# A layer norm split in two, idle matmuls in TensorE's pauses, and three shifts in GpSimd's and TensorE's order

## The chip, the cores and the metric

The kernel runs on one core of one Trainium2 chip. The metric is device microseconds of one execution. TensorE (PE) multiplies, VectorE (DVE) and ScalarE (ACT) work on tiles and evict PSUM, GpSimd (POOL) does small vector work, SyncE (SP) issues nearly all DMAs. All of it is one program with one stream of instructions for each engine; the engines meet only at semaphores.

## The reference, cut to what matters

The input x is [2, 1024, 128]. Six stages follow each other, each with a layer norm ahead of it and a residual add behind it:

```python
x = x + 0.5 * L0_ffn(layernorm(x))     # stage 0: 8 experts, top 2, then the top 512 tokens of each expert
x = x + L0_attn(layernorm(x), keys, values)   # stage 1: 16 heads of 8, 512 keys, relu on q, k, v
x = x + 0.5 * L0_ffn(layernorm(x))     # stage 2
x = x + 0.5 * L1_ffn(layernorm(x))     # stage 3: 8 experts of 128x128, top 2
x = x + L1_attn(layernorm(x), ...)     # stage 4: 16 heads of 8, q and k normed over 128, causal, 1024 keys
x = x + 0.5 * L1_ffn(layernorm(x))     # stage 5
```

The attention is the exact softmax: `softmax(q @ k.T / sqrt(8)) @ v` for each head, in stage 4 with the keys behind the query masked. The expert sum of stages 3 and 5 is `sum over the 2 chosen experts of gate * (x @ We[e] + be[e])`.

## The kernel before, in words

x stands in SBUF as 16 tiles of 128 tokens (8 for each batch) and is updated in place. For each stage VectorE norms the tiles into `XN` (`moments` takes the statistics of four tiles, `normalise_tiles` the aggregate, an inverse square root in 12 small instructions, and the scaling of each tile), TensorE transposes them (`transpose_x`, 4 tiles to a PSUM bank), and ScalarE copies them to `XT`.

**Stages 3 and 5** (`ffn1`). The gates are 16 matmuls with 8 columns. VectorE works out the two experts, then adds for each tile n the 8 experts' outputs from PSUM, 8 instructions (line 1287, semaphore `comb`), and for each four tiles the biases (`add_chunk`, line 1259, semaphore `xadd`). After the last of them stage 3 calls `layernorm(4)` for all 16 tiles.

**Attention** (stages 1 and 4). Head-wise attention with 8 numbers a head would leave TensorE's rows empty, and one bf16 product is not exact enough. So q and k are each split into three bf16 parts (`split` on VectorE for the first chunk, `split_piece` on GpSimd for the others: 4 instructions each for q and k), written to DRAM, and read back as 72 rows of part pairs (`unstack_q`, `stack_q` and the like, on SP). A chunk is 512 tokens; there are four. A *unit* is one chunk of queries and four heads; there are 16 units in an attention. For each unit:

- steps **M**: scores with the queries on partitions (line 890, with a mask in line 893), and VectorE takes their row maxima (line 1388). These results pass through a ring of four PSUM banks.
- GpSimd negates the maxima and splits them into three bf16 parts (`max_parts`, lines 523 to 527).
- step **T**: TensorE transposes the parts (line 902), ScalarE copies them (line 1050), and SP writes them as three more rows, the *shift rows*, under the 72 rows of q (line 330). They subtract the maximum within the next matmul.
- steps **E**: scores with the keys on partitions (line 923), ScalarE's exp (line 1041). On the diagonal GpSimd zeroes the masked corner (line 590), except in units 14 and 15, where TensorE adds a mask.
- steps **V**: four matmuls with the values and ones (line 943). ScalarE evicts the unit's result (**O**), SP gathers the heads with DMAs, and VectorE divides (**F**).

One list, `attention_plan`, sets the order of all steps; each engine walks it and does what is its own. The M of later units are spread between the E of the current one, 17 steps ahead in stage 4. The list also places: R, an eighth of GpSimd's split of chunk 2 or 3 (so that a split stands between the masks); Q, the transposes and scaling ahead of such a split; N and S, norms of q and k; Y, the projection of the first batch (`project`, line 866). In stage 4 the units go through chunk 0, chunk 1, chunk 3, chunk 2, so that the last units have only four groups of keys.

**Idle matmuls.** `keep_clock` issues bf16 matmuls of 512 columns into a bank nobody reads (line 664). Before the change only `ffn0` has them, 20 in each call.

**Start of stage 4.** In program order TensorE transposes a half of x, projects it to q, k and v (line 813), does the same with the second half, then transposes the normed q and k of chunks 0 and 1 (line 847), then begins with M. VectorE takes the statistics of q and k of the first half, norms them, scales chunk 0 (line 1321), splits it (lines 1303 to 1306), and norms and scales chunk 1. SP writes the parts, reads them back and loads them: `scratch`, `stack_q`, `stack_k`.

## Time and profile before

The median of 3 runs is 821.26 us (820.06 to 821.94). The execution that was profiled took 819.04 us; its span from the first to the last instruction is 817.3 us, so 1.7 us lie around it.

| engine | busy us | share of the span |
|---|---|---|
| TensorE | 701.0 | 86% |
| VectorE | 620.3 | 76% |
| ScalarE | 408.3 | 50% |
| GpSimd | 144.5 | 18% |

TensorE's mean granted clock is 0.863 of full speed. It is granted at full speed or at half, so about a quarter of the span passes at half speed, and a matmul that waits for nothing counts as busy for twice as long there. A high share of busy time thus does not say that TensorE does much. Stage 0 ends at about 56 us, stage 1 at 296, stage 2 at 344, stage 3 at 401, stage 4 at 756.

### The profile page before, as it was taken

What the parts mean: (1) busy time and instruction counts of PE and PEld (TensorE: products, weight loads), DVE (VectorE), ACT (ScalarE), POOL (GpSimd) and SP (SyncE); (2) the same over time, 40 slices, a digit from 0 to 9 for tenths busy, and PEclk for the clock granted to TensorE, in tenths of its full rate; (3) what the DMA queues carried; (4) which work ended last, traced back from release to release, by engine and by line L of the source; (5) the groups of instructions that cost most, each with busy time, mean ns of one, the idle gap of its engine ahead of it and who ended that gap; (6) DMA issues with size and microseconds to landing.
All of it is one profiled execution on the core that took longest, in us unless ns stands there. A gap on an engine that the chain in (4) does not pass through costs nothing.

```text
span 817.3 us, 11920 instructions
## 1 busy us (share of the span) xinstructions
PE 701.0 (86%) x3819; PEld 285.2 (35%) x3819; DVE 620.3 (76%) x1626; ACT 408.3 (50%) x819; POOL 144.5 (18%) x454
## 2 busy tenths in 40 slices
PE   5885999999999759889382988999999999895995
PEld 4331222223332143444152532333333343333542
DVE  7674888998988356779965976878889874506798
ACT  4722288887888714120060245267777778661100
POOL 1004212120211000000003245512222223510000
PEclk9895599999999968879786587689999999877798
DMA  4123032210000000000006411243100000000001
GB/s 133 28 56 96 20 83 65 65 29 14 15 15 13 10 7 1 12 1 0 0 1 160 115 44 46 78 102 85 38 9 8 8 8 8 16 13 8 1 0 52
DMA packets 17344, 29.91 MB, mean 37 GB/s; under 512 B 5097, under 2 KB 13561, under 8 KB 16121
## 3 DMA queue, kind: packets, MB, share of 16 engines
q1 hardware_dynamic: 17186, 29.03, 13.9%
q8 instruction: 30, 0.49, 0.3%
q14 instruction: 32, 0.26, 0.1%
q10 hardware_dynamic: 96, 0.13, 0.1%
HBM read 18.25 MB, written 6.16 MB: 30 GB/s over the span
## 4 chain that ended last, share of the span: by engine, by line
PE 57%; DVE 26%; DMA 5%; issue 5%; ACT 3%; POOL 2%; SPq 1%; ACTq 0%; DVEq 0%; POOLq 0%
PE PS L943 15%; PE PS L890 14%; PE PS L923 14%; DVE X L1287 7%; DVE MX L1388 4%; ACT PR L1041 2%; DVE XD L1432 2%; DVE st L1120 2%; PE PS L813 2%; PE PS L893 2%; PE PS L761 1%; DVE XN L1130 1%; SPq L330 1%; DMA QSA<-KSB 1%; PE PS L635 1%
## 5 line engine op out<-in xcount | busy, mean ns | idle before, releaser
L1388 DVE TENSOR_REDUCE MX<-PS 128x1 f32<-128x512 f32 (+3 forms) x560 | 341.9, 668 | 88.9 <-PE PS L890 44.1
L1041 ACT ACTIVATE PR<-PS 128x512 f32<-128x512 f32 (+3 forms) x640 | 301.2, 539 | 126.4 <-PE PS L923 114.2
L890 PE MATMUL PS<-KSB,QSA 72*128 72x512 bf16 (+3 forms) x640 | 228.4, 387 | 15.9 <-issue 7.1
L923 PE MATMUL PS<-QSA,KSB 75*128 75x512 bf16 (+3 forms) x640 | 221.5, 368 | 6.8 <-ACT PR L1041 4.9
L943 PE MATMUL PS<-PR,V 128*16 128x512 f32 (+3 forms) x1280 | 157.4, 561 | 8.8 <-POOL PR L590 4.3
L923 PEld LDWEIGHTS PS<-QSA,KSB 75*128 75x128 bf16 x640 | 61.5, 101 | 187.1 <-ACT PR L1041 126.5
L890 PEld LDWEIGHTS PS<-KSB,QSA 72*128 72x128 bf16 x640 | 66.5, 104 | 77.0 <-DVE MX L1388 25.3
L590 POOL TENSOR_SCALAR_AFFINE_SELECT PR<-PR 128x128 f32<-128x128 f32 x224 | 62.8, 293 | 141.9 <-ACT PR L1041 137.0
L1287 DVE SCALAR_TENSOR_TENSOR X<-PS,SEL,X 128x128 f32<-128x128 f32 x256 | 71.3, 344 | 3.3 <-PE PS L761 1.4
L761 PE MATMUL PS<-We,XD 128*128 128x512 f32 x128 | 66.4, 652 | 4.2 <-DVE X L1287 4.1
L970 ACT ACTIVATE XD<-PS 128x512 f32<-128x512 f32 x24 | 17.7, 764 | 99.0 <-PE PS L607 96.7
L893 PE MATMUL PS<-maskb,identb 128*128 128x128 bf16 x256 | 56.7, 246 | 0.0
L607 PE MATMUL PS<-ident,XN 128*128 128x128 f32 x96 | 22.0, 381 | 28.8 <-DVE XN L1130 28.8
L1050 ACT ACTIVATE KSB<-PS 12x512 bf16<-12x512 bf16 x32 | 18.7, 584 | 50.3 <-PE PS L902 49.6
L943 PEld LDWEIGHTS PS<-PR,V 128*16 128x16 f32 x1280 | 22.8, 95 | 56.7 <-issue 24.5
L1259 DVE SCALAR_TENSOR_TENSOR X<-PS,X 128x512 f32<-128x512 f32 x20 | 13.7, 687 | 32.7 <-PE PS L866 27.8
L761 PEld LDWEIGHTS PS<-We,XD 128*128 128x128 f32 x128 | 24.0, 204 | 38.3 <-issue 21.0
L523 POOL TENSOR_SCALAR MR<-MX 128x16 f32<-128x16 f32 x32 | 8.1, 252 | 163.9 <-issue 93.4
L1432 DVE RECIPROCAL XD<-XD 128x128 f32<-128x128 f32 x20 | 18.9, 946 | 18.3 <-DMA XD<-OG 18.2
L893 PEld LDWEIGHTS PS<-maskb,identb 128*128 128x128 bf16 x256 | 28.7, 112 | 11.8 <-issue 3.0
L566 POOL CAST XD<-XN 128x512 bf16<-128x512 f32 x3 | 1.8, 609 | 172.4 <-DVE XN L1321 172.4
L607 PEld LDWEIGHTS PS<-ident,XN 128*128 128x128 f32 x96 | 15.1, 168 | 38.5 <-DVE XN L1130 33.2
(189 smaller groups left out, 607.9 us busy)
## 6 DMA issues: line engine op xcount, KB each, us to landing
QSA<-scr_q SPq DMA_DIRECT2D x18, 384.0 KB
KSB<-scr_k SPq DMA_DIRECT2D x12, 384.0 KB
XD<-OG SPq DMA_DIRECT2D x124, 32.0 KB
scr_q<-XD SPq DMA_DIRECT2D x24, 128.0 KB, 2.4
QSA<-scr_q SPq DMA_DIRECT2D x12, 192.0 KB
scr_k<-XN SPq DMA_DIRECT2D x12, 128.0 KB, 2.4
KSB<-scr_k SPq DMA_DIRECT2D x6, 192.0 KB
X<-in_L_attn_queries SPq DMA_DIRECT2D x2, 512.0 KB, 3.8
```

The costliest lines, as they stand in the source:

```text
L590: pool.affine_select(out=blk, in_=blk, compare_op=ALU.is_ge, fill=0.0, base=0, pattern=[[1, P]], channel_multiplier=-1).then_inc(sm("pmask ...
L607: pe.transpose(bank(q % 2)[:, (n % 4) * P:(n % 4 + 1) * P], XN[:, n, :], ident[:, :])\
L761: mm = pe.matmul(expert_bank(n, a), XT[:, n * P:(n + 1) * P], We[:, 4 * a:4 * a + 4, :].rearrange("p e o -> p (e o)"), start=True, stop=True)
L890: mm = pe.matmul(dst[:, o:o + w], QS[0:SHIFT_ROW, 2 * b + c, 4 * g + i, s0:s0 + P], KSof(b, t0)[0:SHIFT_ROW, 4 * g + i, tl:tl + w], start= ...
L893: mm = pe.matmul(dst[:, o + w - P:o + w], identb[:, :], maskb[:, :], start=False, stop=True)
L923: mm = pe.matmul(score_bank(n)[:, 0:CH - off], KSof(b, tt * P)[0:ROWS, 4 * g + i, tl:tl + P], QS[0:ROWS, 2 * b + c, 4 * g + i, off:CH], st ...
L943: pe.matmul(bank(6)[32 * i:32 * i + 2 * DH, off:CH], Vof(b, tt)[:, 4 * g + i, :], PR[:, pv % NSLOT, off:CH], start=k2 == 0, stop=k2 == len ...
L1041: act.activation(PR[:, n % NSLOT, off:CH], score_bank(n)[:, 0:CH - off], ACT.Exp)\
L1050: act.activation(MT[:, u % 2, :], bank(at % 4)[0:12, 0:CH // 2].bitcast(BF16), ACT.Copy)\
L1287: ins = dve.scalar_tensor_tensor(out=X[:, n, :], in0=expert_bank(n, e // 4)[:, (e % 4) * D:(e % 4 + 1) * D], scalar=SEL[:, n, e:e + 1], in ...
L1388: dve.tensor_reduce(MX[:, u % 2, t0 // CH, st, i0:i0 + nh], bank(m % 4)[:, 0:nh * w].rearrange("p (i t) -> p i t", i=nh), AX, ALU.max)\
L1432: link(dve.reciprocal(DEN[:, cols], DEN[:, cols]))
```

## The change

1. `ffn1(3)`: behind the sum of tile 13, VectorE takes the statistics of chunks 0 and 1 and norms tiles 0 to 7. Only then it sums tiles 14 and 15. The call of `layernorm(4)` goes. The norm of tiles 8 to 15 is moved into `attention(1, 4)`, behind `prepare(0)`, that is behind the first split.
2. TensorE's order at the start of stage 4 follows: first half, transposes of chunk 0's q and k, then the second half, then chunk 1's. Banks are chosen anew (`xt_bank`, `qkv_bank`) and chunk 0's k parts get a place of their own (`PARTS_K0`).
3. Idle matmuls, 184 more: ahead of transposes, behind gates, between waits for a DMA or a split, and ahead of the last T of either attention.
4. `R` steps: an eighth of a split after every third M, 22 M long, where it was after each of 8 M.
5. `T` of unit 15 stands two E later, with 5 idle matmuls ahead of it. GpSimd's `max_parts(15)` moves from behind the last M to the first E of unit 14.

TensorE at the start of stage 4. `ident,XN` is the transpose of x, `PR,XD` the projection to q, k, v, `ident,QSA` the transpose of q and k, `onesb,identb` an idle matmul, `KSB,QSA` the first M. Before:

```order
L761 MATMUL PS<-We,XD 128x512 x6
L607 MATMUL PS<-ident,XN 128x128 x8
L813 MATMUL PS<-PR,XD 128x384 x8
L607 MATMUL PS<-ident,XN 128x128 x8
L813 MATMUL PS<-PR,XD 128x384 x8
L847 MATMUL PS<-ident,QSA 128x128 x16
L890 MATMUL PS<-KSB,QSA 128x128
```

After:

```order
L775 MATMUL PS<-We,XD 128x512 x6
L609 MATMUL PS<-onesb,identb 128x512 x28
L622 MATMUL PS<-ident,XN 128x128 x8
L862 MATMUL PS<-PR,XD 128x384 x8
L835 MATMUL PS<-ident,QSA 128x128 x8
L609 MATMUL PS<-onesb,identb 128x512 x34
L622 MATMUL PS<-ident,XN 128x128 x8
L862 MATMUL PS<-PR,XD 128x384 x8
L609 MATMUL PS<-onesb,identb 128x512 x4
L835 MATMUL PS<-ident,QSA 128x128 x8
L609 MATMUL PS<-onesb,identb 128x512 x12
L926 MATMUL PS<-KSB,QSA 128x128
```

The second half's projection has moved behind chunk 0's q and k. Of the 78 idle matmuls 34 stand between these two, and 16 behind the second projection, ahead of the first M.

GpSimd in units 2 to 4 of stage 4. `PR<-PR` is a mask, `MR<-MX` the start of a `max_parts`, the rows with `XN` and `XD` are pieces of a split. Before, from the start of chunk 3's split:

```order
L566 CAST XD<-XN 128x512
L590 AFFINE_SELECT PR<-PR 128x128
L568 TENSOR_TENSOR XN<-XN,XD 128x512
L590 AFFINE_SELECT PR<-PR 128x128
L570 CAST XD<-XN 128x512
L523 TENSOR_SCALAR MR<-MX 128x16
```

After, the same place:

```order
L575 CAST XD<-XN 128x512
L599 AFFINE_SELECT PR<-PR 128x128
L532 TENSOR_SCALAR MR<-MX 128x16
L533 CAST MP<-MR 128x4x4
L534 TENSOR_TENSOR MR<-MR,MP 128x16
L535 CAST MP<-MR 128x4x4
L536 TENSOR_TENSOR MP<-MR,MP 128x4x4
L577 TENSOR_TENSOR XN<-XN,XD 128x512
L599 AFFINE_SELECT PR<-PR 128x128 x2
L579 CAST XD<-XN 128x512
```

Two pieces have moved from ahead of the unit's `max_parts` to behind it. In chunk 2's split the pieces stand up to seven masks apart.

GpSimd's last rows: `max_parts(15)` among the last masks. Before:

```order
L590 AFFINE_SELECT PR<-PR 128x128 x12
L523 TENSOR_SCALAR MR<-MX 128x16
L524 CAST MP<-MR 128x4x4
L525 TENSOR_TENSOR MR<-MR,MP 128x16
L526 CAST MP<-MR 128x4x4
L527 TENSOR_TENSOR MP<-MR,MP 128x4x4
L590 AFFINE_SELECT PR<-PR 128x128 x16
```

After:

```order
L599 AFFINE_SELECT PR<-PR 128x128 x28
L532 TENSOR_SCALAR MR<-MX 128x16
L533 CAST MP<-MR 128x4x4
L534 TENSOR_TENSOR MR<-MR,MP 128x16
L535 CAST MP<-MR 128x4x4
L536 TENSOR_TENSOR MP<-MR,MP 128x4x4
```

The 16 masks of unit 13 no longer wait for the last maximum.

The diff, cut to its core (bank numbers in the copies left out):

```diff
-            if causal and u in (4, 5) and 1 <= n < 9:
-                ring.append(("R", u - 2, n - 1))
+            if causal and u in (4, 5) and n % 3 == 1 and n < 24:
+                ring.append(("R", u - 2, n // 3))
...
-                if causal and u == len(units) - 2 and (k, i) == (1, 1):
+                if causal and u == len(units) - 2 and (k, i) == (1, 3):
                     steps.append(("T", u + 1))
...
+        PARTS_K0 = DEN[:, 0:3 * CH // 2].bitcast(BF16).rearrange("p (q c) -> p q c", q=3)
+        def xt_bank(k, q):
+            return bank((2, 6, 2, 3)[q] if k == 4 else q % 2)
+        def qkv_bank(n):
+            return bank((6, 7, 0, 1)[n % 4] if n < J else 4 + n % 4)
...
     # GpSimd
-                elif step[0] == "M" and step[1] == last_unit and step[2] == max_items(...)[-1]:
+                elif step == ("E", last_unit - 1, 0, 0):
                     max_parts(1, last_unit)
...
     # TensorE, ffn0
+                if k != 0:
+                    keep_clock(34)
                 transpose_x(k, 0)
     # TensorE, ffn1
+                if k == 3:
+                    keep_clock(17)
                 transpose_x(k, 0)
                 gates(k, Wg1, 0)
+                keep_clock(4, 6)
                 transpose_x(k, 1)
     # TensorE, attention
                 for half in range(2):
+                    if a == 1:
+                        pe.wait_ge(sm("comb3"), NT if half == 1 else NT - 2)
+                        pe.wait_ge(sm("xadd3"), NCH if half == 1 else NCH - 1)
+                        if half == 0:
+                            keep_clock(28, 6)
                     transpose_x(k, half)
...
                     for n in range(half * J, (half + 1) * J):
+                        if n == 2:
+                            pe.wait_ge(sm("comb3"), NT - 1)
...
+                    if half == 0:
+                        pe.wait_ge(sm("v1"), 2 * J)
+                        transpose_qk(0)
+                        keep_clock(10, 6)
+                        for split in range(2):
+                            pe.wait_ge(sm("parts1"), split + 1)
+                            keep_clock(12, 6)
+                if a == 1:
+                    keep_clock(4, 2)
+                    transpose_qk(1)
+                    for landed in ("scr1_0", "scr1_1", "qstack1_0"):
+                        pe.wait_ge(sm(landed), 16 * 3)
+                        keep_clock(4, 0)
                 if a == 0:
+                    keep_clock(6, 6)
+                    pe.wait_ge(sm("parts0"), 1)
+                    keep_clock(6, 6)
+                    pe.wait_ge(sm("scr0_0"), 16 * 3)
+                    keep_clock(8, 6)
                     pe.wait_ge(sm("k0_stack"), 16 * 3)
-                if a == 1:
-                    transpose_qk(0)
-                    transpose_qk(1)
...
                     elif step[0] == "T":
                         u = step[1]
+                        if u == len(units) - 1:
+                            ring_freed(m - 3)
+                            keep_clock(5, m % 4)
                         pe.wait_ge(sm(f"mp{a}"), u + 1)
...
                 if a == 1:
+                    keep_clock(8, 0)
+                    for piece in range(1, FP):
+                        pe.wait_ge(sm("ctx"), FP * (NCH - 1) + piece)
+                        keep_clock(3, 0)
                     project(B - 1)
...
     # VectorE, ffn1, behind the sum of tile n
+                        if k == 3 and n == 13:
+                            dve.wait_ge(sm(f"xadd{k}"), 2)
+                            moments(0)
+                            moments(1)
+                            normalise_tiles(k + 1, 0, J)
                 add_chunk(k, 1.0, NCH - 1)
-                dve.wait_ge(sm(f"xadd{k}"), NCH)
-                if k == 3:
-                    layernorm(k + 1)
     # VectorE, attention
                     prepare(0)
+                    dve.wait_ge(sm("xadd3"), NCH)
+                    moments(2)
+                    moments(3)
+                    normalise_tiles(k, J, NT)
                     normalise(1)
                     scale(1)
```

## Rows read from the trace of the kernel before

**Rows 1.** The page: granted clock of TensorE in 40 slices of 20.4 us, in tenths.
```profile
PEclk9895599999999968879786587689999999877798
```

**Rows 2.** The page: the chain that ended last, its shares by engine.
```profile
PE 57%; DVE 26%; DMA 5%; issue 5%; ACT 3%; POOL 2%; SPq 1%; ACTq 0%; DVEq 0%; POOLq 0%
```

**Rows 3.** Stretches: length, busy us (instructions) of each engine, clock, DMA share, GB/s.
```profile
98.00:104.00 6.00, 6.00 (x27) 1.50 (x29) 3.63 (x7) 3.19 (x7) 4.61 (x9) 0.63 0.00 0
...
446.00:470.00 24.00, 23.63 (x123) 13.20 (x121) 23.27 (x66) 4.81 (x9) 4.93 (x18) 0.50 0.56 131
...
492.00:502.00 10.00, 8.04 (x40) 2.77 (x39) 3.74 (x7) 4.77 (x11) 7.19 (x16) 0.51 0.30 82
...
520.00:539.00 19.00, 18.99 (x78) 5.99 (x79) 13.35 (x23) 6.05 (x13) 6.65 (x17) 0.50 0.55 133
...
710.00:726.00 16.00, 13.57 (x70) 3.54 (x70) 1.45 (x3) 8.08 (x21) 4.85 (x19) 0.50 0.07 16
728.00:742.00 14.00, 12.47 (x102) 7.13 (x98) 5.03 (x26) 7.38 (x22) 0.00 (x0) 1.00 0.05 11
```

**Rows 4.** Timeline of VectorE and TensorE, 395 to 446: start, duration, instruction.
```profile
396.46 4.08 DVE L1287 SCALAR_TENSOR_TENSOR X<-PS,SEL,X 128x128 f32<-128x128 f32 x13
...
401.37 3.19 DVE L1120 BATCH_NORM_STATS2 st<-X 128x6 f32<-128x128 f32 x16
...
408.31 4.19 DVE L1130 TENSOR_SCALAR XN<-X,mvb,rsb 128x128 f32<-128x128 f32 x16
...
412.16 7.52 PE L813 MATMUL PS<-PR,XD 128*128 128x384 f32 x16 [1.18 <-ACT XD L970]
...
422.22 5.43 PE L813 MATMUL PS<-PR,XD 128*128 128x384 f32 x16 [1.66 <-ACT XD L970]
...
424.38 2.14 DVE L1348 TENSOR_SCALAR QSA<-QSA,mvb,rsb 128x128 f32<-128x128 f32 x8
...
433.46 0.69 DVE L1306 TENSOR_TENSOR XN<-XN 128x512 bf16<-128x512 f32 x1
...
445.41 0.26 PE L890 MATMUL PS<-KSB,QSA 72*128 72x128 bf16 x1 [7.06 <-issue]
```

**Rows 5.** Waits from 484 to 541: us in total, times, longest.
```profile
DVE MX L1388 <- PE PS L890: 8.6, 8, 3.3
DVE MX L1388 <- PE PS L893: 6.7, 7, 2.3
...
PE PS L943 <- POOL PR L590: 3.7, 3, 2.0
```

**Rows 6.** Groups from 484 to 541: busy, mean ns, idle before.
```profile
L568 POOL TENSOR_TENSOR XN<-XN,XD 128x512 f32<-128x512 f32 x2 | 2.3, 1154 | 0.0
```

**Rows 7.** Timeline of GpSimd, TensorE and SyncE, 709 to 738.
```profile
709.21 0.25 POOL L523 TENSOR_SCALAR MR<-MX 128x16 f32<-128x16 f32 x1 [1.96 <-DVE MX L1388]
...
710.73 1.89 POOL L590 TENSOR_SCALAR_AFFINE_SELECT PR<-PR 128x128 f32<-128x128 f32 x7
...
711.99 1.91 PE L943 MATMUL PS<-PR,V 128*16 128x512 f32 x8 [1.94 <-issue]
...
724.94 0.75 SPq L330 DMA_DIRECT2D QSA<-KSB  x1
...
729.68 0.38 PE L923 MATMUL PS<-QSA,KSB 75*128 75x512 bf16 x1
...
734.07 4.08 PE L866 MATMUL PS<-Wo,XD 128*128 128x128 f32 x16
```

**Rows 8.** The chain from 744: start, us, what.
```profile
744.16 2.66 DMA XD<-OG
```

**Rows 9.** Timeline of TensorE: gates at full and half clock, idle matmuls.
```profile
288.51 2.15 PE L613 MATMUL PS<-Wg,XD 128*128 128x8 f32 x16 [2.68 <-ACT XD L970]
...
302.60 3.45 PE L613 MATMUL PS<-Wg,XD 128*128 128x8 f32 x16
...
314.98 1.68 PE L664 MATMUL PS<-onesb,identb 128*128 128x512 bf16 x7
```

More of the change, by code:

```diff
@@ L596, in _, with keep_clock @@
         def _(pe):
+            def keep_clock(times, spare=1):
+                for _ in range(times):
+                    pe.matmul(bank(spare), identb[:, :], onesb[:, :].unsqueeze(1).to_broadcast([P, CH // P, P]),
+                              start=True, stop=True)
             def transpose_x(k, half):
@@ L659, in count_tokens @@
                     mm.then_inc(sm(f"cnt{k}"), 1)
-                def keep_clock(times):
-                    for _ in range(times):
-                        pe.matmul(bank(1), identb[:, :], onesb[:, :].unsqueeze(1).to_broadcast([P, CH // P, P]),
-                                  start=True, stop=True)
                 keep_clock(3)
@@ L849, in transpose_qk @@
                         m += 1
+                for half in range(2):
+                    if a == 1:
[3 more added lines that the diff above has]
+                            keep_clock(28, 6)
+                    transpose_x(k, half)
+                    pe.wait_ge(sm("xt"), NCH * k + 2 * half + 2)
+                    if a == 0:
+                        for c in range(2 * half, 2 * half + 2):
+                            if c >= 2:
+                                pe.wait_ge(sm("qf0"), c - 1)
+                            pe.matmul(bank(4 + c % 2), WT[:, 0, :], XT[:, c * CH:(c + 1) * CH], start=True, stop=True)\
+                                .then_inc(sm("qp0"), 1)
+                        continue
+                    if half == 0:
+                        pe.wait_ge(sm("a1_in"), 16 * 3)
+                        pe.wait_ge(sm("wqkv_in"), 16)
+                    for n in range(half * J, (half + 1) * J):
+                        if n == 2:
+                            pe.wait_ge(sm("comb3"), NT - 1)
+                        if n >= 4:
+                            pe.wait_ge(sm("v1"), 2 * (n - 3))
+                        pe.matmul(qkv_bank(n)[:, 0:3 * D], XT[:, n * P:(n + 1) * P], Wqkv,
+                                  start=True, stop=True).then_inc(sm("qkvp"), 1)
+                    if half == 0:
+                        pe.wait_ge(sm("v1"), 2 * J)
[4 more added lines that the diff above has]
+                            keep_clock(12, 6)
@@ L855, in project @@
+                KSof = (lambda b, t0: KS0) if a == 0 else (lambda b, t0: KS1[:, 2 * b + t0 // CH])
+                Vof = (lambda b, tt: V0[:, tt]) if a == 0 else (lambda b, tt: V1[:, b * J + tt])
+                n = 0
+                pv = 0
+                diags = 0
                 def project(b):
```

47 lines of the change are left out of this document (11 added, 36 removed).

## The prediction

> **What bounds the kernel now.** I read the clock slices first [rows 1]: 10 or so of 40 slices stand well under full speed, at the seams between stages and in the first half of stage 4. TensorE has two granted levels, 1.2 and 2.4 GHz; 5 is the lower. Next the chain's shares [rows 2]: TensorE 57%, VectorE 26%, the DMAs 5%. Then the stretches [rows 3], which tell where the lower clock costs time. From 446 to 470 it does not: VectorE is busy 23.27 of 24 us with the maxima, so TensorE's 23.63 busy us at half clock lie beside it. From 492 to 502 and from 520 to 539 it does: TensorE is busy 8.04 of 10 and 18.99 of 19 us, VectorE only 3.74 and 13.35. From 710 to 726 neither VectorE (1.45) nor ScalarE (8.08) fills the time, TensorE's 13.57 do. Last the waits [rows 5] and the timelines [rows 4, 7] at the edited places: the reader is to see there who comes last.
>
> The sum is made against the profiled execution, 819.04 us with 1.7 us around its span. The median of the three runs, 821.26, is 2.2 us above it; I add these at the end.
>
> **Gates behind idle matmuls (stages 2, 3, 5).** The gates of a second half lie on the chain: norm, transposes, gates, choice of experts. They took 3.45 us at half clock where a first half's took 2.15 at full [rows 9]. So each of three stages can win 1.3 us, 3.9 in all. The transposes win nothing, they follow the norm's tiles. The idle matmuls cost 0.24 us each at full clock (1.68 for 7) [rows 9]: the 34 and 17 fill pauses in which VectorE ends the attention or norms the first half, the 4 come ahead of a wait for the second half. Between the last idle matmul and these gates there are still a pause and 8 transposes, and the clock fell in just such places before. I take half: 2.0; bounds 0 and 3.9.
>
> **Start of stage 1.** 20 idle matmuls (4.8 us) lie under the DMA round trip. The first maxima stay VectorE's. Only 98 to 104, where TensorE is busy 6.00 and VectorE 3.63 [rows 3], could win, 2.4 us at most, and the clock must hold through 20 us of thin work for it. I take 0.3; bounds 0 and 2.4. The 5 ahead of stage 1's last T wait for GpSimd anyway: nothing.
>
> **Start of stage 4.** This is a chain, so I lay the new one beside the old [rows 4].
> - Old: sums of tiles 14 and 15 and the add until 401.37, statistics 3.19, aggregates and inverse root until 408.31, scaling. The projection starts 3.85 us after the scaling does (412.16), takes 7.52; scaling of q and k 424.38 to 426.52; last split ends 434.15; first M 445.41, waiting for the loads.
> - New: from 396.5, statistics of 8 tiles 1.6, aggregates and root 3.1 (3.75 for 16, less half the aggregates), so scaling starts at 401.2. The projection starts at 401.2 + 3.9 = 405.1. 28 idle matmuls last until 396.5 + 6.7 = 403.2, ahead of 8 transposes: no more than 0.3 late. The clock is full here, as in the old second half: 5.43. It ends at 410.8. VectorE has the two sums and the add (4.9) behind the scaling (2.1): free at 408.2. The statistics of q and k, 16 of about 0.25, until 412.3; aggregates and root 3.75; scaling 2.14: 418.2, that is 8.3 earlier than 426.5. Transposes, scaling and split took 7.6 us: last split at 425.8.
> - Behind it, what was in front: statistics, root: 4.7, so the second half's scaling starts at 430.5, its projection at 434.4. TensorE has idle matmuls until about 430 and then a pause and transposes. With 5.43 at full clock it ends at 439.8; then 4 idle, 8 transposes of about 1.0, and 12 idle, 4.8 in all: first M at 444.6. With the old first half's 7.52 it is 446.7.
> So 8.3 us won turn into 0.8, because the second projection now ends the chain. Before, the loads did: M began 11.3 us after the last split, which would now be 437.1. GpSimd's split of chunk 1 starts about 3 us later than now and still ends ahead of the first T, some 11 us behind the first M. I take 1.0 with a quicker first M; bounds −8 (projection and all 50 idle matmuls at half clock) and +2.
>
> **Splits three maxima apart.** GpSimd's split is 4 casts and 4 subtractions, the latter 1.15 us each [rows 6]. Before, 8 pieces stood within 8 M; TensorE waited 3.7 us for masks behind them, and VectorE idled 15.3 us for TensorE's M from 484 to 541 (8.6 + 6.7) [rows 5]. Now two pieces less stand ahead of a unit's `max_parts` and masks wait for one piece at a time. The work stays; the waits are spread. If the clock holds too, 520 to 539 can shrink from 19 to VectorE's 13.35, and 492 to 502 by 3. Bounds 0 and 12 (most of the idle 15.3). The DMA that writes and reads the parts is issued later, but its chunks are needed three units on. I take 5: 2.5 from GpSimd's waits, 2.5 from the clock in part of the two stretches.
>
> **Last shift rows.** Masks of unit 13 started at 710.73 behind `max_parts(15)`, which started at 709.21 and waited for the last maximum; V started at 711.99 [rows 7]. Moved behind, 1.5 us go. The clock fell to half right at this pause and came back after 16 us [rows 3]. At full clock ScalarE's 8.08 busy us go at the pace of 728 to 742: 7.38 in 14 less the projection's 4.08, so 10.9 us instead of 16: 5.1 won. Against it: 5 idle matmuls, 1.2, and T later. Now the shift row is issued at 724.94, is done issuing at 725.69 and lands, by the 2.66 us of another small load [rows 8], at 728.35, where E of unit 15 begins at 729.68 [rows 7]: 1.3 us of slack. T comes two E and a V later, some 1.8, and the E behind it are faster: a new wait of about 1.5. 1.5 + 5.1 − 1.2 − 1.5 = 3.9. At half clock it is 1.5 − 2.4 − 1.5 = −2.4. Bounds −2.4 and 6.6. By the Trainium skill ("DMA: Bandwidth & Descriptors", fixed setup and completion) a small DMA costs about 2.0 us, which would leave 4.6 instead of 3.9.
>
> The 17 idle matmuls ahead of the last projection lie under VectorE's divisions: nothing.
>
> **Sum.** 2.0 + 0.3 + 1.0 + 5.0 + 3.9 = 12.2; 819.04 − 12.2 = 806.8, and with the 2.2 to the median 809.
>
> **Rivals.**
> 1. *The clock falls as now.* For it: it fell before gates that followed transposes, and stood at half for 24 us in which TensorE counts 23.63 busy [rows 3]. Then gates 0, stage 1's start 0, first M at 446.7 (−1.3), splits 2.5, end 0 (the mask wait goes, idle matmuls eat it): 1.2 won, 820. With the end's masks quick enough to keep that one stretch, 817; I put the case at 818.5. By the Trainium skill ("TensorE: Matmul & The Clock Gate", Part 4: PE-mode transpose) transposes do not bring TensorE to full speed; by this rule idle matmuls ahead of transposes carry nothing over them. The gates at half clock behind 8 transposes agree.
> 2. *Splits end too late.* The last piece of chunk 2's split stands 8 steps ahead of the scaling that overwrites its source (before: 53 steps). If GpSimd is behind there, VectorE waits, and the unit's maxima with it: up to the 5 us I count. 814.
> 3. *The last rows end the chain.* T late at half clock, −2.4 for 3.9: 815.3.
> 4. *Slower: the second projection takes the place of the loads.* Its place: between the first split and the first M. If it runs at half clock whole, its 16 passes at about 0.64 take 10.2 instead of 5.43, and the 16 idle matmuls behind it 0.2 more each, 3.4: first M at 452.8, 7.4 later than now. GpSimd's split of chunk 1 then ends with the first T, and its loads come later too. With the clock low there it is so at the gates (0) and the end (−2.4) as well, and 2.5 remain from the splits: −7.4 − 2.4 + 2.5 = 7.3 lost, 828.5. It decides from a first M behind about 450. Against it: before, the clock came up within the first projection, which started as cold.
>
> **Chances.** Forecast 55%, rival 1 20%, rival 2 9%, rival 3 8%, rival 4 8%. The forecast's own range is 803 to 815: the gates' 1.9 and the splits' 5 either way. All together 801 to 820 leaves rival 4 and a little of the forecast's low end out. About 0.2% (1.6 us) is what a measurement of this kernel can tell from no change. Of rival 1 a half lies within it, the rest is faster but for a little. Faster 82%, same 9%, slower 9%.
>
> **What would show it.** The gates of the second half near 2.2 us in stages 2, 3, 5. The last split near 426 and the first M between 443 and 447; the second projection 5.4 to 7.5 long and starting near 434. VectorE's idle time between the second and fifth shift rows half of 15.3. No stretch at half clock behind the last M, and the first V of unit 13 without `max_parts` ahead of its masks. Wrong would be: a first M behind 450; a wait of VectorE for GpSimd at chunk 3's scaling; an E of unit 15 that waits over 3 us for its row; half clock from 520 to 539 as before.

## The result and the profile after

The changed kernel takes 812.26 us in the median (809.58 to 819.89, 11 runs), the kernel before, run beside it, 821.26 (818.39 to 828.87, 11 runs). The ratio is 0.9915, with a 95% interval from 0.9892 to 0.9938: 7.0 us faster, give or take 1.9, where the medians lie 9.0 apart. Ratios leave out executions more than 1.5% above the quickest of their kernel; medians don't. The profiled execution took 812.26 us, its span is 810.5 against 817.3, so 6.8 us went between the two traces. Those 6.8 are followed first. The experiments then show which of them belong to the change and which to this one execution.

The page of the changed kernel: the granted clock in 40 slices, now of 20.3 us, and the chain's shares by engine. They answer to [rows 1, 2].

```profile
PEclk9896599999999998969988656779999999989898
...
PE 60%; DVE 28%; issue 4%; ACT 3%; DMA 2%; POOL 1%; SPq 1%; ACTq 0%; DVEq 0%; POOLq 0%
```

The mean granted clock rose from 0.863 to 0.896. Slices 35 and 36, in the end of stage 4, once 8 and 7, are 9 and 8. The first half of stage 4 (slices 22 to 27) looks no better: 8 6 5 6 7 7 where 6 5 8 7 6 8 stood. The DMA's share of the chain fell from 5% to 2%.

Stretches of the changed kernel, answering to [rows 3], with the same columns; the last two are shifted to the same work.

```profile
98.00:104.00 6.00, 6.00 (x28) 1.53 (x30) 3.89 (x7) 3.33 (x7) 4.63 (x9) 0.66 0.00 0
446.00:470.00 24.00, 23.06 (x116) 10.37 (x117) 22.05 (x65) 5.43 (x11) 8.50 (x23) 0.59 0.52 124
492.00:502.00 10.00, 10.00 (x50) 3.13 (x48) 5.12 (x11) 6.14 (x13) 4.68 (x13) 0.50 0.06 14
520.00:539.00 19.00, 19.00 (x90) 6.74 (x91) 13.45 (x23) 8.47 (x18) 7.03 (x15) 0.59 0.53 133
706.80:722.80 16.00, 14.12 (x92) 4.50 (x91) 3.37 (x7) 10.71 (x27) 5.49 (x21) 0.79 0.07 17
723.20:737.20 14.00, 12.53 (x102) 7.14 (x98) 5.01 (x26) 7.62 (x23) 0.00 (x0) 1.00 0.04 11
```

The two stretches that I wanted from the splits, 492 to 502 and 520 to 539, still stand at half clock or nearly. Half clock from 520 to 539 was one of the signs that I had named for being wrong. The stretch behind the last M rose from 0.50 to 0.79.

The start of stage 4 in the changed kernel, VectorE and TensorE, answering to [rows 4].

```profile
394.91 1.64 DVE L1163 BATCH_NORM_STATS2 st<-X 128x6 f32<-128x128 f32 x8
...
395.14 6.20 PE L609 MATMUL PS<-onesb,identb 128*128 128x512 bf16 x28 [0.90 <-DVE X L1302]
...
401.88 4.09 DVE L1330 SCALAR_TENSOR_TENSOR X<-PS,SEL,X 128x128 f32<-128x128 f32 x13
403.88 5.43 PE L862 MATMUL PS<-PR,XD 128*128 128x384 f32 x16 [1.66 <-ACT XD L1013]
414.00 2.14 DVE L1392 TENSOR_SCALAR QSA<-QSA,mvb,rsb 128x128 f32<-128x128 f32 x8
...
422.94 0.69 DVE L1353 TENSOR_TENSOR XD<-XN,XD 128x512 bf16<-128x512 f32 x1
...
432.18 7.61 PE L862 MATMUL PS<-PR,XD 128*128 128x384 f32 x16 [1.18 <-ACT XD L1013]
439.62 1.03 PE L609 MATMUL PS<-onesb,identb 128*128 128x512 bf16 x4
440.49 1.04 PE L835 MATMUL PS<-ident,QSA 128*128 128x128 f32 x8
441.36 2.75 PE L609 MATMUL PS<-onesb,identb 128*128 128x512 bf16 x12
443.95 0.22 PE L926 MATMUL PS<-KSB,QSA 72*128 72x128 bf16 x1
```

The scaling of q and k ends at 416.1 instead of 426.5, as worked out, and nearly all of it is given back: the second projection ends the chain, and 16 idle matmuls stand behind it. The first M is 1.46 us earlier than before, and 1.54 of that came from stage 2:

The kernel before and then the changed kernel, TensorE in stage 2, the experts' second matmuls of the first tokens (lines 717 and 718, now 728 and 729).

```profile
324.51 2.08 PE L717 MATMUL PS<-KSB,W 128*128 128x512 f32 x2
326.38 1.67 PE L718 MATMUL PS<-KSB,W 128*128 128x512 f32 x2
```
```profile
324.53 1.12 PE L728 MATMUL PS<-KSB,W 128*128 128x512 f32 x2
325.49 1.02 PE L729 MATMUL PS<-KSB,W 128*128 128x512 f32 x2
```

So the gain is booked, each number a difference of the same instruction's start in the two traces: 1.54 us at these four matmuls of stage 2, −0.08 from there to the first M, 0.68 to the second T of stage 4, −0.57 and −0.36 from there to unit 12's eviction, 3.55 from there to unit 14's eviction, 1.99 behind it, of which 1.5 are the second half's gates of stage 5. Together 6.75 of the 6.8. Stage 1 is the same to 0.03 us once its first maxima run.

The gates of stages 2, 3 (the second halves) and 5 in the changed kernel:

```profile
302.61 3.45 PE L628 MATMUL PS<-Wg,XD 128*128 128x8 f32 x16
...
349.07 3.45 PE L628 MATMUL PS<-Wg,XD 128*128 128x8 f32 x16
...
758.26 1.92 PE L628 MATMUL PS<-Wg,XD 128*128 128x8 f32 x16
```

The first half's gates of stage 3, behind 17 idle matmuls and 8 transposes, did run at full clock:

```profile
336.65 3.83 PE L609 MATMUL PS<-onesb,identb 128*128 128x512 bf16 x17
340.32 1.04 PE L622 MATMUL PS<-ident,XN 128*128 128x128 f32 x8
341.70 1.92 PE L628 MATMUL PS<-Wg,XD 128*128 128x8 f32 x16 [0.34 <-ACT XD L1013]
```

They took 3.42 before, at a granted clock of 0.5 from 341.3 on. All eight profiles with these idle matmuls have 1.9 there, and the five others that are read 3.4. It buys nothing: the second half's transposes wait for the norm.

And its end of stage 4, answering to [rows 7]:

```profile
708.90 1.05 PE L982 MATMUL PS<-PR,V 128*16 128x512 f32 x8
...
714.98 0.25 POOL L532 TENSOR_SCALAR MR<-MX 128x16 f32<-128x16 f32 x1
...
722.53 0.75 SPq L339 DMA_DIRECT2D QSA<-KSB  x1
...
724.91 0.38 PE L962 MATMUL PS<-QSA,KSB 75*128 75x512 bf16 x1
```

The first V of unit 13 runs at full clock and waits for no `max_parts`. The shift row is issued at 722.53, and the first E of unit 15 runs 2.38 us later with no wait in front of it.

### The profile page after: what moved, and what is told of

Read it like the earlier page. It is cut to its first block, busy times and chain, and to the rows that moved or that the text cites. A ratio compares the mean times of both kernels' runs of the same rounds, so it can differ in the third digit from the quotient of the medians.

```text
span 810.5 us, 12302 instructions
## 1 busy us (share of the span) xinstructions
PE 735.2 (91%) x4003; PEld 294.6 (36%) x4003; DVE 621.4 (77%) x1638; ACT 408.6 (50%) x819; POOL 145.7 (18%) x454
## 4 chain that ended last, share of the span: by engine, by line
PE 60%; DVE 28%; issue 4%; ACT 3%; DMA 2%; POOL 1%; SPq 1%; ACTq 0%; DVEq 0%; POOLq 0%
PE PS L982 16%; PE PS L962 15%; PE PS L926 14%; DVE X L1330 6%; DVE MX L1436 6%; PE PS L609 2%; ACT PR L1084 2%; PE PS L862 2%; DVE st L1163 1%; DVE XD L1480 1%; PE PS L775 1%; DVE XN L1173 1%; PE PS L929 1%; PE PS L650 1%; PE PS L622 1%
## 5 line engine op out<-in xcount | busy, mean ns | idle before, releaser
L1436 DVE TENSOR_REDUCE MX<-PS 128x1 f32<-128x512 f32 (+3 forms) x560 | 341.3, 668 | 84.3 <-PE PS L926 44.0
L926 PEld LDWEIGHTS PS<-KSB,QSA 72*128 72x128 bf16 x640 | 65.4, 103 | 67.2 <-DVE MX L1436 30.5
L609 PE MATMUL PS<-onesb,identb 128*128 128x512 bf16 x224 | 55.4, 396 | 5.0 <-DVE XD L1482 3.8
L1093 ACT ACTIVATE KSB<-PS 12x512 bf16<-12x512 bf16 x32 | 18.7, 585 | 36.7 <-PE PS L941 36.0
L1302 DVE SCALAR_TENSOR_TENSOR X<-PS,X 128x512 f32<-128x512 f32 x20 | 13.7, 687 | 29.0 <-PE PS L902 24.1
L609 PEld LDWEIGHTS PS<-onesb,identb 128*128 128x128 bf16 x224 | 21.6, 101 | 34.1 <-DVE XD L1482 5.8
```

Source lines behind the costliest of these rows:

```text
L609: pe.matmul(bank(spare), identb[:, :], onesb[:, :].unsqueeze(1).to_broadcast([P, CH // P, P]), start=True, stop=True)
L926: mm = pe.matmul(dst[:, o:o + w], QS[0:SHIFT_ROW, 2 * b + c, 4 * g + i, s0:s0 + P], KSof(b, t0)[0:SHIFT_ROW, 4 * g + i, tl:tl + w], start= ...
L1093: act.activation(MT[:, u % 2, :], bank(at % 4)[0:12, 0:CH // 2].bitcast(BF16), ACT.Copy)\
L1436: dve.tensor_reduce(MX[:, u % 2, t0 // CH, st, i0:i0 + nh], bank(m % 4)[:, 0:nh * w].rearrange("p (i t) -> p i t", i=nh), AX, ALU.max)\
```

## The experiments

Eleven kernels ran, one of them twice, each in five rounds against the kernel before. Gains in us are worked out from the ratios, with 820 us. Two stretches are read in all their profiles. *The maxima*: from ScalarE's copy of the shift rows of unit 1 to that of unit 6, 98.54 us in the kernel before. *The end*: from the eviction of unit 12 to that of unit 14, 23.05 us. Half-clock time is worked out from a row as 2 × (1 − clock) × length; the clock has two digits, so it is known to about 1 us in the maxima.

### The parts alone

**e1_splits**, the spread of the splits alone:

```diff
-            if causal and u in (4, 5) and 1 <= n < 9:
-                ring.append(("R", u - 2, n - 1))
+            if causal and u in (4, 5) and n % 3 == 1 and n < 24:
+                ring.append(("R", u - 2, n // 3))
```

> The kernel before with one part of the change: the eighths of GpSimd's splits of chunks 3 and 2 stand three maxima apart. Theory A (from the two traces: between the first M and unit 12 nothing was won in the end): 0, that is 820 to 822 against the kernel before, span 816.5 to 818; the idle time of VectorE between the second and the fifth shift rows stays within 2 us of 15.3, and half clock from 520 to 539 stays. Rival B (my forecast's term, hidden in the changed kernel by something else that cost as much): 3 to 5 us faster by itself, the stretch from 480.67 to 543.77 (second to fifth row in the trace before, 63.1 us) shorter by as much.

Measured: 821.01 us (814.08 to 829.34), ratio 0.9974, interval 0.9943 to 1.0005. The ratio gives 2.1 us, which the interval doesn't tell from nothing nor from 4; by the medians it is 0.5 slower. Its profiled execution, 829.34, is its longest. It isn't in the ratio nor in the table below, and is used only where said.

**e2_end**, the last shift rows alone, without idle matmuls:

```diff
-                if causal and u == len(units) - 2 and (k, i) == (1, 1):
+                if causal and u == len(units) - 2 and (k, i) == (1, 3):
...
-                elif step[0] == "M" and step[1] == last_unit and step[2] == max_items(...)[-1]:
+                elif step == ("E", last_unit - 1, 0, 0):
                     max_parts(1, last_unit)
```

> The kernel before with the last shift rows later (T of unit 15 two E later, GpSimd's max_parts of unit 15 behind the last masks), without the 5 idle matmuls. Theory A (the move alone removes the wait of the first V of unit 13, and with it the pause at which the clock fell): 3.5 to 4.7 us faster; first V of unit 13 1.05 us long at full clock, projection of the first batch 4.7 us earlier relative to the masks of unit 13. Rival B (the 5 idle matmuls carry the clock over the pause at T): 0 to 1.5 us faster, half clock for some 10 us or more behind that V.

Measured: 817.38 us (813.11 to 826.01), ratio 0.9951, 0.9918 to 0.9985: 4.0 us. In its profile the end took 20.56 us instead of 23.05, 2.5 won with some 14 us of half clock still in it. The 5 idle matmuls aren't what the gain rests on. The time is theory A's; the clock is as rival B had it, and the clock part of A (full clock behind the first V of unit 13) fell.

**e3_order**, the new order at the start of stage 4 alone: norm of the first half in front of the last sums, TensorE's order and banks, and none of the idle matmuls.

> The kernel before with the first half's norm in front of the last two sums and TensorE's new order at the start of stage 4, its banks too, but without any of the new idle matmuls, splits and last rows as before. Theory A (the second projection ends the chain at the new order as the loads did at the old): within 1 us of before, first M between 443 and 447 (before 445.41). Rival B (the 78 idle matmuls there carry the clock): without them the second projection runs some 8 to 10 us, the first M stands at 447 to 451, and the kernel is 2 to 5 us slower. Rival C (the idle matmuls themselves are what ate the 8 us won at q and k): first M at 440 or earlier, up to 5 us faster.

Measured: 816.96 us (815.28 to 824.97), ratio 0.9968, 0.9944 to 0.9993: 2.6 us. The time is more than theory A's 1 us, though the interval (0.6 to 4.6 us) reaches to it. The first M stands at 444.59, within theory A's range; counted from the first sum of stage 3 it comes 82.30 us behind, where before it was 83.58. Its rows, the two projections and the second half's q and k transposes:

```profile
405.53 7.70 PE L855 MATMUL PS<-PR,XD 128*128 128x384 f32 x16 [1.18 <-ACT XD L988]
...
436.10 7.78 PE L855 MATMUL PS<-PR,XD 128*128 128x384 f32 x16 [1.18 <-ACT XD L988]
...
443.71 1.04 PE L830 MATMUL PS<-ident,QSA 128*128 128x128 f32 x8
444.59 0.22 PE L908 MATMUL PS<-KSB,QSA 72*128 72x128 bf16 x1
```

Without the 28 idle matmuls ahead of it the first projection took 7.70 instead of 5.43. The three kernels of the new order without them (e3, e5, e12) have 7.7, the seven with them 5.4, 8 transposes and a wait of 1.66 us lying between the idle matmuls and the projection. Without the 16 behind the second one, the first M followed its end by 0.7 us instead of 4.2. The second effect is the larger: the new order by itself wins 1.3 us at the first M, and with its idle matmuls −0.1 to 0.6 (seven profiles).

**e4_seams**, idle matmuls alone, at the seams:

```diff
     # ffn0
+                if k != 0:
+                    keep_clock(34)
                 transpose_x(k, 0)
     # ffn1
+                if k == 3:
+                    keep_clock(17)
                 transpose_x(k, 0)
                 gates(k, Wg1, 0)
+                keep_clock(4, 6)
                 transpose_x(k, 1)
     # attention, stage 4
+                    keep_clock(8, 0)
+                    for piece in range(1, FP):
+                        pe.wait_ge(sm("ctx"), FP * (NCH - 1) + piece)
+                        keep_clock(3, 0)
                     project(B - 1)
```

> The kernel before with idle matmuls alone, at the seams: 34 ahead of stage 2, 17 ahead of stage 3, 4 behind the first gates of stages 3 and 5, 17 ahead of the last projection. Theory A (the differences at these places between the two traces are theirs): 3.0 us faster, in two pieces: the second-half matmuls of line 717 in stage 2 at full clock (from 3.5 to 1.1 us at 324 to 328, 1.5 won on the chain), and the second half's gates of stage 5 at 1.77 instead of 3.26 (1.5 won); nothing at the gates of stages 2 and 3. Rival B (they came from where the clock's phase stood for other reasons): under 1 us, both places at half clock as before.

Measured: 820.99 us (814.95 to 827.64), ratio 1.0006, 0.9969 to 1.0042. Theory A fell: the four matmuls of stage 2 and the gates of stage 5 (3.46) ran at half clock here. What I had read as two effects of the idle matmuls doesn't come with them each time. e1's profile, without any of them, has the same four matmuls of stage 2 at full clock, 1.13 and 1.02 us for two each. So they aren't needed for it either; most likely it is a matter of where a half-clock stretch happens to begin.

### The change with parts taken out

**e5_no_idle**, the changed kernel without its 184 new idle matmuls:

> The changed kernel without any of its 184 new idle matmuls: new norm order, spread splits and last rows later stay. Theory A (the parts add up and the idle matmuls are worth nothing: alone, the splits gave 0.26%, the last rows 0.49%, the order 0.32%, the idle matmuls at the seams none): a ratio of 0.989 to 0.993 to the kernel before, 812 to 815. Rival B (the idle matmuls are what holds the clock at the start of stage 4, ahead of the last T and at stage 5's gates): 3 to 5 us slower than the changed kernel, a ratio of 0.995 to 0.998.

Measured: 813.32 us (806.19 to 821.93), ratio 0.9931, 0.9901 to 0.9962. It lies at theory A's upper end, with an interval that reaches into rival B's range, and within the interval of the changed kernel: all 184 are worth 1.3 us by the two ratios, which isn't told from nothing. Its profile is the shortest of all, 804.5.

**e6_splits_as_before**, the changed kernel with the R steps of before:

> The changed kernel with GpSimd's splits where they were, an eighth behind each of eight maxima. Theory A (splits worth 0 to 2 us, as alone): a ratio of 0.991 to 0.995. Rival B (my forecast of 5 us, which needs the clock that the other parts carry): 0.997 or more, the stretch from the second to the fifth row of stage 4 4 to 5 us longer than in the changed kernel. Rival C (the spread costs: the stretch between these rows was 0.5 us shorter only): 0.990 or less.

Measured: 814.44 us (809.28 to 818.76), ratio 0.9914, 0.9882 to 0.9947, the changed kernel's own. Theory A fits. Rival B, my forecast of 5 us, is out: it needs 0.997, and the interval ends at 0.9947.

**e7_end_as_before**, the changed kernel with T of unit 15 and `max_parts` where they were, and without the 5 idle matmuls:

> The changed kernel with T of unit 15 and GpSimd's max_parts of unit 15 where they were, and without the 5 idle matmuls ahead of T. Theory A (the move is worth the same 3 to 4 us as alone): a ratio of 0.9955 to 0.9965, the first V of unit 13 behind max_parts and half clock for 12 us or more behind it. Rival B (the clock there is a matter of the execution, not of the move): within 1.5 us of the changed kernel, 0.991 to 0.9935.

Measured: 817.17 us (811.34 to 824.24), ratio 0.9944, 0.9913 to 0.9975: 2.4 us are lost again, and the end takes 23.18 us instead of 19.50. The ratio lies between the two theories and its interval overlaps the changed kernel's, so the time alone decides nothing. The end decides for theory A there: 17.2 us at half clock, and as long as in the three other kernels with the old last rows.

### More idle matmuls

**e8_idle_unit13**, the changed kernel and 10 more in unit 13:

```diff
                             diags += 4
+                            if u == len(units) - 3:
+                                ring_freed(m - 3)
+                                keep_clock(4 if k2 == 0 else 2, m % 4)
                             pe.wait_ge(sm("pmask"), diags)
```

> The changed kernel with 10 more idle matmuls, 4 ahead of the first V of unit 13 and 2 ahead of its other three, where TensorE waits for ScalarE's exp and GpSimd's masks. Theory A (the thin work there is what lets the clock fall behind the first V: half clock from 713 to 720 in the changed kernel): no half clock between 706 and 725, 1 to 2.5 us faster than the changed kernel, a ratio of 0.988 to 0.991. Rival B (they take 0.24 to 0.4 us each on the path and the clock falls all the same): 1 to 3 us slower than the changed kernel.

Measured: 811.41 us (808.46 to 813.61, 6 runs), ratio 0.9879, 0.9838 to 0.992. No half clock was left in the end, as theory A had it. Its ratio lies at theory A's lower end; whether it beats the changed kernel is e13's question.

**e9_idle_unit2**, e8 with `keep_clock(3, ...)` ahead of each V of unit 2:

> The kernel of e8 (the change and 10 idle matmuls in unit 13) with 3 more ahead of each of the four V of unit 2 in stage 4, one of which waited 1.4 to 1.8 us for a mask near 488, right ahead of a stretch at half clock. Theory A (that wait is what lets the clock fall there): full clock from 486 to 502, the stretch from the second to the sixth row 2 to 3 us shorter at its quickest, a ratio of 0.983 to 0.987. Rival B (the clock falls at another place of the same region, and 12 idle matmuls cost 3 to 5 us): 0.988 to 0.993, as many us at half clock from 480 to 560 as the others (20 to 48).

Measured: 812.01 us (808.92 to 816.32), ratio 0.9899, 0.9864 to 0.9934. The clock fell all the same, near 489, came back near 495.5, and fell again from 519 to 536. But this doesn't refute theory A. The V that waits for a mask belongs to unit 1, so its wait stayed as long as it was, and the first of the new idle matmuls came 6 us behind it:

```profile
487.43 0.63 PE L992 MATMUL PS<-PR,V 128*16 128x256 f32 x8 [1.81 <-POOL PR L603]
...
493.71 1.49 PE L613 MATMUL PS<-onesb,identb 128*128 128x512 bf16 x3
```

Theory A wasn't tested.

**e10_idle_maxima**, e8 with `keep_clock(1, ...)` ahead of 12 of unit 4's maxima:

> The kernel of e8 with one idle matmul ahead of each of 12 maxima's matmuls of unit 4, where VectorE is busy all the time with maxima and norms and TensorE waits in short pieces (busy 0.6 to 0.9 of each us from 504 to 518), ahead of the longest stretch at half clock (518 to 537). Theory A (these thin us are what lets the clock fall): no half clock from 513 to 537, 3 to 5 us faster than e8, a ratio of 0.982 to 0.986. Rival B: the clock falls there all the same, and they cost 0 to 3 us: 0.988 to 0.992.

Measured: 814.07 us (810.72 to 818.4), ratio 0.9934, 0.9909 to 0.9959. A half-clock stretch still stood there, from 522 to 532. This kernel doesn't test its theory A either: the twelve idle matmuls, ahead of the 9th to the 20th M of unit 4, ran between 487.4 and 504.5 us, and the thin work that they were meant for lies behind them, from 506 to 521 in this profile. By the ratio it is slower than e8; the intervals (0.9838 to 0.992 and 0.9909 to 0.9959) overlap a little.

**e12_end_idle_only**, e8 with no idle matmuls but the 15 in units 13 and 14:

> The kernel of e8 without the new idle matmuls at the seams and at the starts of stages 1 and 4 and ahead of the last projection; those of unit 13 (10) and ahead of the last T (5) stay. Theory A (only these 15 are worth something: e5 without any had 0.9931, the changed kernel with all of its own 0.9915): a ratio of 0.988 to 0.991. Rival B (the 78 at the start of stage 4 are worth 2 us or more): 0.991 to 0.995.

Measured: 813.63 us (809.65 to 815.39), ratio 0.9919, 0.9888 to 0.995: this tells neither theory from the other.

**e13_unit13_again**, e8 once more:

> The same kernel as e8, to see whether its lead over the changed kernel (0.9879 against 0.9915, on six runs) is real. Theory A (the 10 idle matmuls in unit 13 spare the half clock behind the first V there, about 1 to 2 us): 0.987 to 0.9905. Rival B (chance: the clock's course differs from execution to execution by more than that): 0.991 to 0.994.

Measured: 812.37 us (808.43 to 814.26), ratio 0.9889, 0.9838 to 0.994. Both ratios lie 2 to 3 us ahead of the changed kernel's, and both intervals reach over it. No version is shown to beat the changed kernel.

### What the profiles say when laid side by side

The maxima and the end, in this order, as stretches with the columns of [rows 3]. First the kernel before:

```profile
465.99:564.53 98.54, 90.20 (x551) 33.88 (x549) 78.59 (x164) 51.31 (x116) 40.56 (x118) 0.78 0.29 70
708.55:731.60 23.05, 19.58 (x122) 5.97 (x121) 2.87 (x5) 13.62 (x36) 5.50 (x21) 0.63 0.05 12
```

The changed kernel:

```profile
463.85:562.96 99.11, 95.25 (x551) 35.21 (x549) 78.28 (x164) 51.79 (x117) 41.08 (x118) 0.74 0.28 68
707.34:726.84 19.50, 17.49 (x127) 5.89 (x126) 2.86 (x5) 13.56 (x37) 5.14 (x20) 0.82 0.06 15
```

e2, the last rows alone:

```profile
466.47:568.00 101.53, 93.84 (x551) 35.94 (x549) 78.75 (x164) 51.23 (x116) 41.05 (x118) 0.74 0.28 67
712.15:732.71 20.56, 19.02 (x122) 5.75 (x121) 2.85 (x5) 13.63 (x37) 5.14 (x20) 0.67 0.06 13
```

e3, the order alone:

```profile
464.96:561.42 96.46, 87.73 (x550) 33.15 (x549) 77.98 (x164) 51.08 (x116) 40.96 (x118) 0.81 0.30 70
705.78:728.80 23.02, 19.59 (x122) 5.97 (x121) 2.87 (x5) 13.59 (x37) 5.50 (x21) 0.63 0.05 13
```

e5, no idle matmuls, and behind its two stretches SyncE's shift row of unit 15 and the E that reads it:

```profile
466.20:558.68 92.48, 86.79 (x551) 32.67 (x549) 77.66 (x164) 51.17 (x117) 40.57 (x118) 0.84 0.30 73
702.64:719.09 16.45, 13.96 (x122) 4.72 (x121) 2.88 (x5) 13.21 (x36) 5.15 (x20) 1.00 0.08 18
...
714.93 0.75 SPq L339 DMA_DIRECT2D QSA<-KSB  x1
...
717.16 0.39 PE L941 MATMUL PS<-QSA,KSB 75*128 75x512 bf16 x1
```

e6, splits as before:

```profile
464.17:560.74 96.57, 88.03 (x551) 33.33 (x549) 78.03 (x164) 51.13 (x116) 40.78 (x118) 0.81 0.30 70
705.36:726.83 21.47, 19.98 (x127) 6.08 (x126) 2.88 (x5) 13.62 (x36) 5.16 (x20) 0.68 0.06 14
```

e8, with 15 idle matmuls in the end:

```profile
465.42:563.72 98.30, 93.51 (x550) 35.24 (x549) 79.54 (x164) 51.88 (x116) 41.11 (x118) 0.76 0.28 69
707.75:726.48 18.73, 16.50 (x137) 5.98 (x136) 2.87 (x5) 13.27 (x36) 5.14 (x20) 1.00 0.07 16
```

All kernels but e1 in one table, in us (half clock worked out as said):

| kernel | R steps | start of stage 4 | maxima | at half clock | end | at half clock |
|---|---|---|---|---|---|---|
| before | before | before | 98.54 | 43.4 | 23.05 | 17.1 |
| e2 | before | before | 101.53 | 52.8 | 20.56 | 13.6 |
| e4 | before | before | 101.66 | 52.9 | 23.13 | 17.1 |
| e3 | before | new, no idle | 96.46 | 36.7 | 23.02 | 17.0 |
| e6 | before | new | 96.57 | 36.7 | 21.47 | 13.7 |
| after | spread | new | 99.11 | 51.5 | 19.50 | 7.0 |
| e7 | spread | new | 92.36 | 27.7 | 23.18 | 17.2 |
| e8, e13 | spread | new | 98.30, 98.26 | 47.2 | 18.73, 18.73 | 0 |
| e5 | spread | new, no idle | 92.48 | 29.6 | 16.45 | 0 |
| e12 | spread | new, no idle | 95.93 | 40.3 | 18.73 | 0 |
| e9 | spread | new | 95.39 | 30.5 | 20.31 | 3.2 |
| e10 | spread | new | 95.29 | 26.7 | 20.34 | 3.3 |

*The end.* The code of e5 and e2 is the same there, and they differ in the clock: 4.1 us for 13.6 us at half clock, 0.30 us for each. The four kernels with the old end, 17.1 at half clock, take 23.0 to 23.2; by this price a moved end would take 16.45 + 5.15 = 21.6. The removed wait is thus worth 1.5 us, if the price from these two points holds on to 17.1. After and e6, with 5 idle matmuls, lie 0.9 us above the same line, e8 with 15 lies 2.3 above, e9 and e10 2.9. The move took the pause away in all of them, yet half-clock time stayed in e2 and e6, 14 us of it, and was gone in e5, which has no idle matmul at all.

*The maxima.* The five kernels with the old R steps lie on one line: from 36.7 to 52.9 us at half clock the length grows by 5.1 us, 0.32 for each. Those with spread splits lie below it at the same half clock: after by 2.1 us, e5 1.8, e7 1.3, e8 1.5, e12 1.7. That is what the spread is worth behind the new start of stage 4; it doesn't shorten the half-clock time. Behind the old start there is only e1's long execution, and it lies on the line, 102.39 us with 55 at half clock:

```profile
472.69:575.08 102.39, 97.27 (x550) 35.29 (x549) 78.61 (x164) 52.01 (x116) 40.88 (x118) 0.73 0.28 67
```

So the 1.3 to 2.1 us aren't shown for both starts, and the timed runs don't show them either: e1 has 2.1 with an interval from −0.4 to 4.7, e6 against the changed kernel nothing.

e9 lies 0.9 above the line, and e10 some 2.0 above it: against the others with spread splits (1.7 below) their 12 idle matmuls cost 2.6 and 3.7 us.

## Why the prediction was right, and where it was not

809 with a range from 801 to 820 was forecast, 812.26 came; the kernel is faster, as 82 in 100 had it. The sum of 12.2 us was too high by some 5, and its terms fared differently. What carried the gain is the change of the last shift rows, whose mechanism was largely right. The range says little for the rest: it would have held for anything from 1 to 20 us won.

- **Gates, 2.0 forecast.** Stages 2 and 3: nothing in the changed kernel, 3.45 us as before [rows 9]. Stage 5: 1.5 us in this trace, and in none of the other profiles (e5 3.45, e4 3.46; the way from the eviction of unit 14 to the last sum took 79.8 us in the changed kernel and 81.5 to 82.0 in all others). The step that failed is "I take half": the clock wasn't carried over to the second half's gates. That was rival 1 as to the gates, but not for its reason. Over 8 transposes alone full clock was carried, at stage 3's first half and at the first projection of stage 4. In stage 2 it fell at 300.1, 3 us into a pause of 3.39 us; in stage 3 at 344.5, as the 4 idle matmuls ended, and a pause of 2.51 us followed. In both the clock was at half before the second half's 8 transposes began. By the Trainium skill ("TensorE: Matmul & The Clock Gate", Part 4: PE-mode transpose) transposes do not bring TensorE to full speed; 2.27 us of them and 3.45 us of gates behind, all at half clock, agree, but transposes didn't end full clock here. The term was also read a little low: the 2.15 us of [rows 9] ran at a granted 0.88, and gates at full clock took 1.9.
- **Not forecast: 1.5 us in stage 2**, at four matmuls of lines 728 and 729. Of eight profiles with the idle matmuls of the seams three have it (after, e6, e7: 75.3 us from stage 1's last eviction to the first sum of stage 3, the others 76.9 to 77.0), of the five others in the table none. But e1's has it too, 75.3 us without any of them. Six profiles without them are too few to say whether the idle matmuls make it more frequent.
- **Start of stage 1, 0.3.** 0.0: the clock was 0.66 from 98 to 104 instead of 0.63 and the maxima started as before.
- **Start of stage 4, 1.0.** The chain came as worked out, once the 1.54 us from stage 2 are taken off: last split at 423.6 (425.8 less 1.5 is 424.3), second projection from 432.18 (434.4 less 1.5), 7.61 long. The first M then came 0.08 later than before in relative terms, since the 4 and 12 idle matmuls stand on the path behind the projection. I had counted them (4.8 us with the transposes, measured 4.2), but as a fixed part of the new chain. e3 shows that the order alone wins 1.3.
- **Splits, 5.0.** The mis-sized term. The 2.5 from GpSimd's waits were right in kind as far as the profiles go: 1.3 to 2.1 at equal half clock, in the kernels with the new start of stage 4. The 2.5 from the clock rested on "if the clock holds too", and came to nothing: 51.5 us at half clock instead of 43.4. In the trace the two cancel: VectorE's waits from 484 to 541, 15.3 us before [rows 5], are still 14.6:

```profile
DVE MX L1436 <- PE PS L926: 8.7, 7, 2.1
...
DVE MX L1436 <- PE PS L929: 5.9, 8, 1.6
...
PE PS L982 <- POOL PR L599: 1.8, 1, 1.8
```

  TensorE's waits for masks halved, 3.7 to 1.8, and VectorE gained next to nothing by it. From 492 to 502 TensorE was busy all 10 us at half clock, so TensorE was last there. Rival 2 didn't occur: VectorE waits for no piece of GpSimd's split there.
- **Last shift rows, 3.9.** 3.55 in the trace, and its parts: the wait 1.5 (forecast 1.5); the clock 10.1 us less at half clock, at 0.30 each 3.0 (forecast 5.1 for all of it; 17.1 us at 0.30 are the 5.15 that only a kernel without half clock there, as e5, gets); the 5 idle matmuls 0.9 (forecast 1.2); the wait of E 0 (forecast 1.5). That last step failed by its price for the DMA, 2.66 us counted from the end of the issue [rows 8]. The row came no more than 2.38 us after the issue began in the changed kernel and 2.23 in e5. By the Trainium skill ("DMA: Bandwidth & Descriptors", Anatomy of one DMA — SWDGE (gpsimd) path) the fixed part of a DMA that GpSimd issues is about 2.0 us. These rows are issued by SyncE; both bounds leave room for that price, and it was the nearer one.
- **The rivals.** Rival 1 was right on the gates, on the start of stage 1 and on the splits (2.5 for them), and wrong on the end, where it had 0. Rival 3's −2.4 is out: e2's end stood at half clock for 13.6 us and was still 2.5 us shorter than before. Rival 4 needed a first M behind 450; no kernel with the new order had it. In e3, without idle matmuls, both projections began at half clock and came to full clock on their way (7.70 and 7.78 us, granted 0.70 and 0.69), and its first M was at 444.59. No projection of the new order took more than 7.8 us; rival 4 had priced one at 10.2.

What the trace alone would have made me say wrongly: the books of the two traces put 3 us on stage 2 and stage 5, and nothing on the first half of stage 4. The timed runs say otherwise: e4 (idle matmuls at the seams) −0.5, e3 (order) 2.6, e2 (last rows) 4.0, e1 (splits) 2.1. These four sum to 8.3, each known to 2 to 3 us; the whole change has 7.0, give or take 1.9. Of the four, only the order and the last rows are told from nothing.

**What stays open.** The three kernels with the old start of stage 4 have 43 to 53 us at half clock in the maxima; the eight with the new start and no idle matmuls added there (e9, e10 left out) have 28 to 52, on average 39.6 against 49.7. At 0.32 a microsecond this would be 3.2 us for the new order, more than the 1.3 at the first M, and it would fit e3's 2.6. But the two groups overlap, and nothing here shows why the order should do it. What lets the clock fall in the maxima stays open as well, since neither e9 nor e10 had its idle matmuls at the place that it was about. Nor was the obvious next kernel run: the 28 idle matmuls ahead of the first projection kept, the 16 behind the second dropped.

## What to carry to other kernels

Price a half-clock stretch from rows, here 0.3 us for each microsecond, and don't book its return for a particular stretch. At the end of stage 4 the pause ahead of it was taken away, which paid about 1.5 us by itself, but the half-clock time behind it was still 0, 7, 14 and 14 us in four kernels with that pause gone. Idle matmuls belong only where TensorE waits anyway and where the work that they are for follows without a long pause: over 8 transposes and 1.7 us of waiting they kept the first projection at full clock, with pauses of 2.5 and 3.4 us on the way they did nothing for the gates. Behind the last link of a chain they are simply added to it. Look up in the profile where an idle matmul really lands before you conclude from it. And two profiles are one draw each: a difference of 1.5 us at one place counts only when other kernels with the same code show it too.

## What the runs showed that I had not expected

- The half-clock time of the maxima was 51.5 us in the changed kernel and 27.7 in e7, whose code is the same there, and the stretch 99.1 and 92.4 us long. The same kernel (e8, e13) gave 98.30 and 98.26, yet its timed runs spread from 808.4 to 814.3. By the Trainium skill ("TensorE: Matmul & The Clock Gate", Part 1) how many matmuls run cold at a kernel's start differs from run to run; the runs here show such differences in its middle.
- A TensorE that counts as busy is no guard: from 446 to 470 the kernel before had it 23.63 of 24 us busy at half clock.
- With fifteen idle matmuls in the end the clock was at full speed there in three profiles and nearly so in two, and they cost 2.3 us. e5 had full clock there in its one profile without any, and its end was the shortest, 16.45 us.
